# Which engine takes the remainder of the third and of the fourth turned probability tile, in a four-layer attention kernel

## The chip, the core and the metric

The kernel runs on one core of one Trainium2 chip. Its engines take their instructions in the order of the program, each from its own queue: TensorE (PE, with its weight loads as PEld), VectorE (DVE), ScalarE (ACT), GpSimd (POOL), and SyncE (SP), which here only issues DMAs. They meet at semaphores. The metric is the device time of one execution in microseconds. A matmul of a 128x128 weight with 512 columns is called a product here.

## The reference

Four layers are applied to x of shape (4, 512, 512), in float32. The third carries the change.

```python
x = x + _L0_xattn_ref(_layernorm(x), ctx, Wq, bq, Wk, bk)     # one head, probabilities times x
x = x + _L0_ffn_ref(_layernorm(x), weight, bias)              # ternary weights
x = x + _L1_xattn_ref(_layernorm(x), ctx, mask, Wq, Wk, Wv, Wo)
x = x + _L1_ffn_ref(_layernorm(x), w_gate, w_up, w_down)      # SwiGLU, 2 of 4 kept

# third layer: 16 query heads of 128, 8 key/value heads, each serves two query heads
q, k, v = text @ Wq, vision @ Wk, vision @ Wv
attn = softmax(q @ k.T / sqrt(128))                           # (512, 512) for a batch and a head
out = concat_heads(attn @ v) @ Wo
```

## The kernel before

The four batches are worked as two **pairs**; a pair goes through all four layers before the next begins. A float32 matrix A is kept as a rounded part and a **remainder**, A minus that part, and each matrix product is made of three products (rounded by rounded, and twice rounded by remainder). So most things take two steps after TensorE: ScalarE copies the rounded part out, and another engine subtracts to get the remainder.

In the third layer a pair runs 8 **groups** of two query heads, written g0 to g7. A group has 4 **heads** (b, h): batch b of the pair and head h of the group, in the order (0,0), (0,1), (1,0), (1,1). While a head is multiplied with the values, the scores of the head after it are made. One head of the program, by the names of its steps:

- `T` j: 4 transposes on TensorE turn column block j of the probabilities (512 x 128) and leave it in PSUM; ScalarE copies it, VectorE makes its remainder.
- `S` i: 3 products, the scores of row block i for the head ahead. VectorE adds the mask and takes the row minimum (L1157), ScalarE takes the exponential (L949).
- `RS` i: VectorE takes the reciprocal of the row sums (L1167), GpSimd multiplies the probabilities by it (L661). This is the **normalisation** of row block i. The numbers 0 to 3 make the "third" the one of i = 2.
- `TZ` q, q = 0, 1: for the head ahead, blocks 2 and 3 are not turned on TensorE but brought through memory. VectorE transposes in 32x32 blocks (L1182), SyncE stores the tile to DRAM (`blocks<-turned`) and loads it back turned (`area<-blocks`), as soon as the head in work has emptied its output bank.
- `TD` q: ScalarE copies the rounded part of a tile so brought (L972). `TL` q: its remainder, on VectorE for q = 0 (L1174) and on GpSimd for q = 1 (L679). These are "the third" and "the fourth probability tile".
- `PV` j: 3 products of the values with turned block j, in one PSUM bank over j. `PV` 2 waits for `TL` 0 and `PV` 3 for `TL` 1. After `PV` 3, ScalarE and VectorE take the result out.
- `Q`, `K`, `V`: projections of 12, 6 and 12 products (those of `V` half as wide). `Y` i: 6 products that multiply with Wo; VectorE adds the result to x (L1202). `WK`, `WV`, `WQ`, `WO`: splitting of a loaded weight, ScalarE first, then GpSimd (L672).

The order is written out by hand as one list, and every engine walks it and picks out its own steps. `head` gives the list of a head with six gaps g0 to g5 for the work between, and `group_order` fills the gaps. The steps of a head are, in this order: T0, S0, T1, S1, PV0, RS0, S2, PV1, RS1, TD0, S3, TD1, RS2, then gap 2, RS3, TL0, TL1, TZ0, TZ1, then gap 3 (a `Q`), PV2, PV3. The Q of a head is needed by S0 of the next head; its remainder (L1144) stands behind TZ1 on VectorE.

Groups 2 to 5 are a loop of two trips over an even and an odd group; g0, g1, g6 and g7 are written out. g7 turns all its blocks on TensorE. SyncE has one loop of three trips over two groups each. The line that a PE wait turns on is this one, for a brought tile:

```python
pe.wait_ge(turn_split[j - (NT - TURNED)], cnt.value(ring, n + 1))
```

Of the kernel before, what the change touches and what calls it, by code (L numbers as in the profile page):

```python
# [91 lines left out]
def first_layers_order(first):  # L92
# [8 lines left out]
    else:  # L101
# [9 lines left out]
        n[0][0][1], s[0][0][3], xt[1][2], n[0][0][2], n[0][0][3], xt[1][3], ("V", 1, 0), ("TZ", 0, 0), ("TZ", 0, 1),  # L111
# [161 lines left out]
TURNS = (GROUPS - 1) * 2 * HPG  # L273


def build(nc, x_in, xt_in, ctxt_in, mask_in, wqk0_in, bqk0_in, w0t_in, b0_in,
# [5 lines left out]
    with ExitStack() as es:  # L282
# [188 lines left out]
        def _(sp):  # L471
# [38 lines left out]
            def turn_blocks(pair, k, n):  # L510

                turns, heads = n + pair * TURNS, n + pair * GROUPS * HPG * 2
# [6 lines left out]
                for q in range(TURNED):  # L519
# [3 lines left out]
                                 blocks[k][q].rearrange("a q n -> q a n")).then_inc(turn_landed[q], 16)  # L523

            for pair in range(PAIRS):
# [47 lines left out]
                with sp.Fori(0, GROUPS // 2 - 1) as two:  # L573
                    split = sp.snap(two * W_TWO + w_base)
                    n = sp.snap(two * 8)
                    for k in range(3):
                        turn_blocks(pair, k % 2, n + k)
                    sp.wait_ge(w_split, split + 8)
                    stand(sp)
                    load_wo(two, 1)  # L580
                    sp.wait_ge(w_split, split + 9)
                    stand(sp)
                    load_qk(two + 1, 0)
                    load_v(two + 1)
                    for k in range(3, 7):
                        turn_blocks(pair, k % 2, n + k)
                    sp.wait_ge(w_split, split + 14)
                    stand(sp)
                    load_wo(two + 1, 0)
                    sp.wait_ge(w_split, split + 15)  # L590
                    stand(sp)
                    load_qk(two + 1, 1)
                    turn_blocks(pair, 1, n + 7)
                for k in range(3):
# [3 lines left out]
                turn_blocks(pair, 1, 3 * 8 + 3)  # L598
# [22 lines left out]
        def _(pool):  # L621
# [433 lines left out]
        def _(dve):  # L1055
# [24 lines left out]
            def steps(order, pair):  # L1080
                for e in order:
# [89 lines left out]
                    elif op == "TL" and e[1] == 0:  # L1171
                        hi, lo = across[0]
# [133 lines left out]
```

## Time and profile before

| | us |
|---|---|
| median of 3 runs | 1582.4 |
| lowest, highest | 1581.63, 1583.71 |
| the profiled execution, its device time | 1584.03 |
| its span in the profile | 1582.2 |
| granted TensorE clock, mean | 0.997 of 2.4 GHz |

The groups of pair 0 take the window from 92.8 to 553.8 us of the span, those of pair 1 the one from 875.6 to 1335.9 us. In a view of the profile an engine's row gives when a run of like instructions began and how long it took from there; in brackets stands how long the engine had been idle before it and what ended this.

### The profile page before, as it was taken

The numbers are of one execution on the slowest core, as the hardware profiler recorded it, in microseconds if no ns is written. First come the engines' busy times: TensorE is split into PE (matmuls) and PEld (weight loads), VectorE is DVE, ScalarE is ACT, GpSimd is POOL, SyncE is SP. The second block draws the span as 40 slices with busy tenths as digits, with TensorE's granted clock in tenths as the row PEclk, the third lists the DMA queues.
The fourth block names the chain that finished last, engine by engine and source line by source line (L and its number), as shares of the span: only waits on it lengthen the run. The fifth ranks groups of instructions, "written<-read, shape, count | busy, mean of one in ns | idle before, by whom it ended". The sixth has DMA issues, their size and how long they took to land.

```text
span 1582.2 us, 22807 instructions
## 1 busy us (share of the span) xinstructions
PE 1539.9 (97%) x7260; PEld 1257.2 (79%) x7260; DVE 1025.0 (65%) x2071; ACT 769.4 (49%) x1480; POOL 696.1 (44%) x624
## 2 busy tenths in 40 slices
PE   9989999999999999999999899999999999999998
PEld 7767887787878788888877678877878778888886
DVE  7867777777776463445567777776777675535534
ACT  6565565555555442232446655554555554332321
POOL 4534544444443263453444544443552451742632
PEclk9999999999999999999999999999999999999999
DMA  5013322332221120220230233322332210210201
GB/s 199 32 59 126 103 90 100 111 103 84 96 90 41 54 81 14 67 66 14 86 135 17 94 104 111 117 81 84 116 109 81 67 67 27 80 54 27 66 0 53
DMA packets 95343, 122.81 MB, mean 78 GB/s; under 512 B 5648, under 2 KB 63504, under 8 KB 95120
## 3 DMA queue, kind: packets, MB, share of 16 engines
q1 hardware_dynamic: 94960, 120.35, 23.1%
q8 instruction: 46, 0.75, 0.2%
q10 hardware_dynamic: 288, 1.31, 0.2%
q14 instruction: 49, 0.40, 0.1%
HBM read 88.08 MB, written 33.55 MB: 77 GB/s over the span
## 4 chain that ended last, share of the span: by engine, by line
PE 66%; POOL 12%; issue 8%; ACT 6%; DVE 6%; DMA 1%; POOLq 0%; DVEq 0%; ACTq 0%; SPq 0%
PE bank L719 44%; PE bank L905 10%; PE bank L868 7%; POOL area L672 4%; POOL prob L661 3%; POOL area L679 3%; PE bank L744 3%; ACT prob L949 2%; DVE prob L1157 1%; PE bank L738 1%; PE bank L827 1%; ACT xn L992 1%; ACT area L972 1%; DVE area L1064 1%; ACT area L967 1%
## 5 line engine op out<-in xcount | busy, mean ns | idle before, releaser
L719 PE MATMUL bank<-xt,area 128*128 128x512 f32 x2304 | 538.2, 390 | 1.8 <-DVE prob L1209 1.4
L719 PE MATMUL bank<-area 128*128 128x512 f32 (+1 forms) x2160 | 523.9, 380 | 3.7 <-DVE area L1064 1.4
L719 PEld LDWEIGHTS bank<-xt,area 128*128 128x128 f32 x2304 | 431.1, 188 | 92.3 <-DVE prob L1209 2.2
L719 PEld LDWEIGHTS bank<-area 128*128 128x128 f32 x2160 | 374.5, 190 | 71.8 <-DVE area L1064 2.3
L661 POOL TENSOR_SCALAR prob<-prob,srec,any_valid 128x512 f32<-128x512 f32 x256 | 213.2, 835 | 398.6 <-DVE srec L1167 395.5
L672 POOL TENSOR_TENSOR area<-raw,area 128x512 fp32r<-128x512 f32 (+2 forms) x136 | 222.3, 1643 | 155.7 <-ACT area L1030 155.2
L868 PE MATMUL bank<-area,v_all 128*128 128x512 f32 x768 | 224.5, 402 | 21.2 <-DVE area L1064 7.8
L1064 DVE TENSOR_TENSOR area<-bank,area 128x512 fp32r<-128x512 f32 x256 | 174.8, 689 | 95.9 <-ACT area L1003 42.9
L949 ACT ACTIVATE prob<-prob,smin 128x512 f32<-128x512 f32 x256 | 184.4, 720 | 75.7 <-DVE smin L1157 74.2
L683 POOL TENSOR_TENSOR area<-prob,area 128x512 fp32r<-128x512 f32 x64 | 110.8, 1763 | 237.6 <-ACT area L1045 237.6
L1209 DVE TENSOR_TENSOR prob<-bank,xn 128x512 f32<-128x512 f32 x64 | 44.3, 691 | 255.3 <-ACT xn L1034 252.8
L868 PEld LDWEIGHTS bank<-area,v_all 128*128 128x128 f32 x768 | 137.0, 188 | 70.9 <-POOL area L679 27.3
L1157 DVE CUSTOM_DVE_ANT_0 prob<-bank,mask_add 128x512 f32<-128x512 f32 x256 | 174.7, 685 | 23.1 <-PE bank L719 16.8
L905 PE MATMUL bank<-area 128*128 128x512 f32 x768 | 178.0, 390 | 0.8 <-POOL area L683 0.8
L905 PEld LDWEIGHTS bank<-area 128*128 128x128 f32 x768 | 143.9, 188 | 32.1 <-POOL area L683 2.1
L1202 DVE TENSOR_TENSOR x<-bank,x 128x512 f32<-128x512 f32 x192 | 128.8, 688 | 39.9 <-PE bank L719 22.5
L1182 DVE STREAM_TRANSPOSE turned<-prob 128x512 f32<-128x512 f32 x112 | 117.2, 1085 | 45.2 <-POOL prob L661 45.2
L1034 ACT ACTIVATE xn<-bank 128x512 f32<-128x512 f32 x64 | 38.2, 596 | 217.5 <-PE bank L719 217.5
L967 ACT ACTIVATE area<-bank 128x512 fp32r<-128x512 f32 x160 | 94.6, 596 | 95.9 <-PE bank L744 80.2
L1003 ACT ACTIVATE area<-bank 128x512 fp32r<-128x512 f32 x96 | 57.0, 594 | 135.9 <-PE bank L719 135.9
L1030 ACT ACTIVATE area<-raw 128x512 fp32r<-128x512 f32 (+2 forms) x136 | 100.0, 749 | 24.2 <-DMA raw<-in_L_ffn_w_gate_up 12.8
L1045 ACT ACTIVATE area<-prob 128x512 fp32r<-128x512 f32 x64 | 40.0, 633 | 100.7 <-DVE prob L1259 100.7
(86 smaller groups left out, 1350.1 us busy)
## 6 DMA issues: line engine op xcount, KB each, us to landing
blocks<-turned SPq DMA_DIRECT2D x112, 256.0 KB, 2.0
area<-blocks SPq DMA_DIRECT2D x112, 256.0 KB, 2.9
raw<-in_L_ffn_w_gate_up SPq DMA_DIRECT2D x32, 512.0 KB, 3.5
raw<-in_L_xattn_Wqk SPq DMA_DIRECT2D x16, 640.0 KB, 4.6
raw<-in_L_xattn_Wo SPq DMA_DIRECT2D x16, 512.0 KB, 3.6
raw<-in_L_ffn_w_down SPq DMA_DIRECT2D x16, 512.0 KB, 3.6
raw<-in_x_cols SPq DMA_DIRECT2D x8, 512.0 KB, 6.6
x<-in_x SPq DMA_DIRECT2D x4, 1024.0 KB, 8.1
```

Of the source, the lines that this page charges most:

```text
L661: pool.tensor_scalar(prob[:, u, i, :], prob[:, u, i, :], srec[:, u, i:i + 1], any_valid[:, b:b + 1], ALU.mult, ALU.mult).then_inc(norm_don ...
L672: pool.tensor_tensor(dst[1], src, dst[0].bitcast(F32), ALU.subtract)\
L683: pool.tensor_tensor(h_t[1][:, e[1], r], h_f[:, r, :], h_t[0][:, e[1], r].bitcast(F32), ALU.subtract).then_inc(h_split, 1)
L719: last = nc.tensor.matmul(dst, w, m, start=(k, i) == (0, 0), stop=(k, i) == (len(pairs) - 1, 2))
L868: last = nc.tensor.matmul(o_ps[:, :], w, m, start=(j, k) == (0, 0), stop=(j, k) == (NT - 1, 2))
L905: last = nc.tensor.matmul(bank[RINGS["yf"][at["yf"] % 4]][:, :], w, v, start=(k, m) == (0, 0), stop=(k, m) == (NR - 1, 2))
L949: nc.scalar.activation(prob[:, u, i, :], prob[:, u, i, :], ACT.Exp, bias=smin[:, u, i:i + 1], scale=-1.0, accum_out=ssum[:, u, i:i + 1]).t ...
L967: nc.scalar.activation(dst[0], src, ACT.Copy).then_inc(hi_done, 1)
L1064: V.tensor_tensor(dst[1], src, dst[0].bitcast(F32), ALU.subtract).then_inc(bump, amount)
L1157: V.tensor_tensor_reduce(out=prob[:, u, i, :], in0=score_ps[at["s"] % 2][:, :], in1=mask_add[:, b, :], scale=1.0, scalar=MIN_START, op0=AL ...
L1182: V.transpose(turned[q].rearrange("p (c i r) -> p c i r", c=4, i=NT), src)\
L1202: V.tensor_tensor(x[:, b, i, :], src, x[:, b, i, :], ALU.add).then_inc(taken[ring], 1)
```

## The change

Six edits, all in the third layer:

1. `TL` 0 goes from VectorE to GpSimd and stands behind RS2, ahead of gap 2 and of RS3. `TL` 1 goes from GpSimd to VectorE and stands where it was, behind RS3.
2. The first two heads of g0, (0,0) and (0,1), turn blocks 2 and 3 on TensorE as well. Their `TZ`, `TD`, `TL` and DMAs go, and 4 `T` for each pair of batches come; in these heads `Q` stands ahead of the next head's `TZ`.
3. In odd groups the first `Y` of batch 1 moves in head (0,0) from behind PV3 to ahead of RS3 (gap 2).
4. `WK` (and `WV` in odd groups) moves from the end of head (0,0) to behind S1 of head (0,1).
5. SyncE issues the loads of Wo, Wqk and Wv behind the blocks of the fourth head of a group, no longer ahead of them.
6. SyncE's loop has its first trip written out, since that one is shorter by two heads.

```diff
-        n[0][0][1], s[0][0][3], xt[1][2], n[0][0][2], n[0][0][3], xt[1][3], ("V", 1, 0), ("TZ", 0, 0), ("TZ", 0, 1),
+        n[0][0][1], s[0][0][3], xt[1][2], n[0][0][2], n[0][0][3], xt[1][3], ("V", 1, 0),
...
-    return [t[0], s[0], t[1], s[1], *g0, v[0], n[0], s[2], *g1, v[1], n[1], ("TD", 0), s[3], ("TD", 1), n[2], *g2,
-            n[3], ("TL", 0), ("TL", 1), *tz, *g3, v[2], *g4, v[3], *g5]
+    if not brought:
+        return [t[0], s[0], t[1], s[1], *g0, v[0], t[2], n[0], s[2], *g1, v[1], t[3], n[1], s[3], *g2, n[2], v[2], n[3],
+                *g3, *tz, v[3], *g4, *g5]
+    return [t[0], s[0], t[1], s[1], *g0, v[0], n[0], s[2], *g1, v[1], n[1], ("TD", 0), s[3], ("TD", 1), n[2], ("TL", 0), *g2,
+            n[3], ("TL", 1), *tz, *g3, v[2], *g4, v[3], *g5]
...
-    o = head(0, 0, (0, 1, odd), [], k1, v1[0], [("Q", 1, 0)], v1[1], [*yp[0], ("WK",), *wv])
-    o += head(0, 1, (1, 0, odd), [], yp[1], yp[2], [("Q", 1, 1)], [("WQ", 0)], [*yp[3], ("WO", 0)])
+    early, late = (yp[0], []) if odd else ([], yp[0])
+    o = head(0, 0, (0, 1, odd), [], k1, [*v1[0], *early], [("Q", 1, 0)], v1[1], late, not first, not first)
+    o += head(0, 1, (1, 0, odd), [("WK",), *wv], yp[1], yp[2], [("Q", 1, 1)], [("WQ", 0)], [*yp[3], ("WO", 0)], not first, True)
...
-                    elif op == "TL" and e[1] == 1:
-                        hi, lo = across[1]
-                        pool.wait_ge(hi_done, cnt.value("hi", made["turned", 1]))
-                        pool.tensor_tensor(lo, lo.bitcast(F32), hi.bitcast(F32), ALU.subtract).then_inc(turn_split[1], 1)
+                    elif op == "TL" and e[1] == 0:
+                        hi, lo = across[0]
+                        pool.wait_ge(hi_done, cnt.value("hi", made["turned", 0]))
+                        pool.tensor_tensor(lo, lo.bitcast(F32), hi.bitcast(F32), ALU.subtract).then_inc(turn_split[0], 1)
...
+                for k in range(2 if first else 0, 4):
+                    turn_blocks(pair, k % 2, n + k)
+                sp.wait_ge(w_split, split + 8)
+                stand(sp)
+                load_wo(two, 1)
+                sp.wait_ge(w_split, split + 9)
+                stand(sp)
+                load_qk(two + 1, 0)
+                load_v(two + 1)
+                for k in range(4, 8):
+                    turn_blocks(pair, k % 2, n + k)
```

GpSimd's queue in g1, from head (0,0) into head (1,0), before. `prob<-prob,srec` is a normalisation, `area<-area` a remainder of a brought tile, `area<-raw` the splitting of a weight.

```order
L661 TENSOR_SCALAR prob<-prob,srec,any_valid 128x512 x4
L679 TENSOR_TENSOR area<-area 128x512
L672 TENSOR_TENSOR area<-raw,area 128x256
L672 TENSOR_TENSOR area<-raw,area 128x512
L661 TENSOR_SCALAR prob<-prob,srec,any_valid 128x512 x4
L679 TENSOR_TENSOR area<-area 128x512
L672 TENSOR_TENSOR area<-raw,area 128x512 x3
```

The same stretch after the change:

```order
L690 TENSOR_TENSOR area<-area 128x512
L672 TENSOR_SCALAR prob<-prob,srec,any_valid 128x512
L683 TENSOR_TENSOR area<-raw,area 128x256
L683 TENSOR_TENSOR area<-raw,area 128x512
L672 TENSOR_SCALAR prob<-prob,srec,any_valid 128x512 x3
L690 TENSOR_TENSOR area<-area 128x512
L672 TENSOR_SCALAR prob<-prob,srec,any_valid 128x512
L683 TENSOR_TENSOR area<-raw,area 128x512 x3
```

The remainder now stands ahead of the fourth normalisation of its head, where it stood behind all four.

TensorE's queue in g0, head (0,0), before, from T1 to the end of the head. `ident,prob` are transposes of T, `area,v_all` the products of PV, `area 128x512` with 3 those of S, `xt,area` with 12 those of Q, 128x256 those of V.

```order
L744 MATMUL bank4<-ident,prob 128x4x32 x4
L719 MATMUL bank3<-area 128x512 x3
L868 MATMUL bank6<-area,v_all 128x512 x3
L719 MATMUL bank2<-area 128x512 x3
L868 MATMUL bank6<-area,v_all 128x512 x3
L719 MATMUL bank3<-area 128x512 x3
L719 MATMUL bank1<-xt,area 128x512 x12
L868 MATMUL bank6<-area,v_all 128x512 x3
L719 MATMUL bank5<-area 128x256 x12
L868 MATMUL bank6<-area,v_all 128x512 x3
```

The same stretch after the change:

```order
L755 MATMUL bank4<-ident,prob 128x4x32 x4
L730 MATMUL bank3<-area 128x512 x3
L879 MATMUL bank6<-area,v_all 128x512 x3
L755 MATMUL bank5<-ident,prob 128x4x32 x4
L730 MATMUL bank2<-area 128x512 x3
L879 MATMUL bank6<-area,v_all 128x512 x3
L755 MATMUL bank4<-ident,prob 128x4x32 x4
L730 MATMUL bank3<-area 128x512 x3
L879 MATMUL bank6<-area,v_all 128x512 x3
L730 MATMUL bank1<-xt,area 128x512 x12
L879 MATMUL bank6<-area,v_all 128x512 x3
L730 MATMUL bank5<-area 128x256 x12
```

Two T more stand in the row, and PV2 has moved ahead of Q.

## Rows read from the trace of the kernel before

**Rows 1.** The page: busy us of each engine, share of the span, instructions.

```profile
PE 1539.9 (97%) x7260; PEld 1257.2 (79%) x7260; DVE 1025.0 (65%) x2071; ACT 769.4 (49%) x1480; POOL 696.1 (44%) x624
```

**Rows 2.** The waits, whole span: us in total, times, longest.

```profile
PEld bank L868 <- POOL area L679: 27.3, 42, 1.4
```

**Rows 3.** Timeline of g3, head (0,0) into (0,1), TensorE: start, us, what.

```profile
262.59 0.97 PE L868 MATMUL bank<-area,v_all 128*128 128x512 f32 x3
264.48 0.97 PE L868 MATMUL bank<-area,v_all 128*128 128x512 f32 x3 [0.92 <-POOL area L679]
...
266.67 0.60 PE L744 MATMUL bank<-ident,prob 128*128 128x128 f32 x4
267.02 0.94 PE L719 MATMUL bank<-area 128*128 128x512 f32 x3
```

**Rows 4.** The same stretch, GpSimd.

```profile
260.23 1.62 POOL L661 TENSOR_SCALAR prob<-prob,srec,any_valid 128x512 f32<-128x512 f32 x2 [1.99 <-DVE srec L1167]
262.08 1.10 POOL L661 TENSOR_SCALAR prob<-prob,srec,any_valid 128x512 f32<-128x512 f32 x1 [0.23 <-DVE srec L1167]
263.15 1.28 POOL L679 TENSOR_TENSOR area<-area 128x512 fp32r<-128x512 f32 x1
```

**Rows 5.** The same stretch, VectorE.

```profile
261.84 0.69 DVE L1174 TENSOR_TENSOR area<-area 128x512 fp32r<-128x512 f32 x1
263.37 2.08 DVE L1182 STREAM_TRANSPOSE turned<-prob 128x512 f32<-128x512 f32 x2 [0.83 <-POOL prob L661]
```

**Rows 6.** Timelines of the fourth layer: VectorE with two SBUF inputs beside GpSimd.

```profile
637.79 0.78 DVE L1231 TENSOR_TENSOR xn<-prob 128x512 bf16<-128x512 f32 x1
...
635.61 2.42 POOL L672 TENSOR_TENSOR area<-raw,area 128x1024 fp32r<-128x1024 f32 x1
...
576.76 1.84 DVE L1231 TENSOR_TENSOR xn<-prob 128x512 bf16<-128x512 f32 x1
...
575.64 5.23 POOL L672 TENSOR_TENSOR area<-raw,area 128x1024 fp32r<-128x1024 f32 x2 [0.17 <-ACT area L1030]
```

**Rows 7.** Timeline of g3, head (1,0) into (1,1), TensorE.

```profile
290.56 1.96 PE L868 MATMUL bank<-area,v_all 128*128 128x512 f32 x6
...
294.10 0.94 PE L719 MATMUL bank<-area 128*128 128x512 f32 x3
...
296.02 0.85 PE L868 MATMUL bank<-area,v_all 128*128 128x512 f32 x3
```

**Rows 8.** The same stretch, GpSimd and VectorE.

```profile
287.49 2.74 POOL L661 TENSOR_SCALAR prob<-prob,srec,any_valid 128x512 f32<-128x512 f32 x3
...
288.89 0.69 DVE L1174 TENSOR_TENSOR area<-area 128x512 fp32r<-128x512 f32 x1
290.79 2.08 DVE L1182 STREAM_TRANSPOSE turned<-prob 128x512 f32<-128x512 f32 x2 [1.21 <-POOL prob L661]
292.80 0.65 DVE L1144 SCALAR_TENSOR_TENSOR area<-bank,area 128x512 fp32r<-128x512 f32 x1
...
295.01 0.69 DVE L1064 TENSOR_TENSOR area<-bank,area 128x512 fp32r<-128x512 f32 x1 [0.37 <-ACT area L967]
```

**Rows 9.** Timeline of g0, heads (0,0) and (0,1), TensorE.

```profile
96.84 0.93 PE L868 MATMUL bank<-area,v_all 128*128 128x512 f32 x3 [1.29 <-DVE area L1064]
...
104.10 0.95 PE L868 MATMUL bank<-area,v_all 128*128 128x512 f32 x3 [1.56 <-DVE area L1174]
...
117.29 0.96 PE L868 MATMUL bank<-area,v_all 128*128 128x512 f32 x3 [0.93 <-POOL area L679]
...
120.78 0.46 PE L868 MATMUL bank<-area,v_all 128*128 128x512 f32 x1
```

**Rows 10.** Timeline of g3, head (1,1): ScalarE's copy of both brought tiles, SyncE's loads of them.

```profile
300.23 1.14 ACT L972 ACTIVATE area<-area 128x512 fp32r<-128x512 f32 x2
...
294.21 1.18 SPq L522 DMA_DIRECT2D area<-blocks  x2
```

**Rows 11.** The page, DMA issues: KB, us from issue to landing.

```profile
area<-blocks SPq DMA_DIRECT2D x112, 256.0 KB, 2.9
```

More of the change, by code:

```diff
@@ L110, in first_layers_order, with head @@
         ("Q", 0, 0), ("LN", 1), ("V", 0, 0), s[0][0][0], s[0][0][1], ("Q", 0, 1), ("V", 0, 1), xt[1][0], n[0][0][0], s[0][0][2], xt[1][1],
-        n[0][0][1], s[0][0][3], xt[1][2], n[0][0][2], n[0][0][3], xt[1][3], ("V", 1, 0), ("TZ", 0, 0), ("TZ", 0, 1),
+        n[0][0][1], s[0][0][3], xt[1][2], n[0][0][2], n[0][0][3], xt[1][3], ("V", 1, 0),
     ]
-def head(b, h, ahead, g0, g1, g2, g3, g4, g5, turn=True):
+def head(b, h, ahead, g0, g1, g2, g3, g4, g5, brought, turn):
     *ahead, odd = ahead
-    t, v = [("T", b, h, j) for j in range(NT - TURNED)], [("PV", b, h, j, odd) for j in range(NT)]
+    t, v = [("T", b, h, j) for j in range(NT)], [("PV", b, h, j, odd) for j in range(NT)]
     s, n = [("S", *ahead, i) for i in range(NT)], [("RS", ahead[1], ahead[0], i) for i in range(NT)]
     tz = [("TZ", ahead[1], q) for q in range(TURNED)] if turn else []
-    return [t[0], s[0], t[1], s[1], *g0, v[0], n[0], s[2], *g1, v[1], n[1], ("TD", 0), s[3], ("TD", 1), n[2], *g2,
-            n[3], ("TL", 0), ("TL", 1), *tz, *g3, v[2], *g4, v[3], *g5]
+    if not brought:
[3 more added lines that the diff above has]
+            n[3], ("TL", 1), *tz, *g3, v[2], *g4, v[3], *g5]
 def group_order(first, odd, turn=True):
@@ L510, in turn_blocks @@
             def turn_blocks(pair, k, n):
-                turns, heads = n + pair * TURNS, n + pair * GROUPS * HPG * 2
+                turns, heads = n + (pair * BROUGHT - 2), n + pair * HEADS
                 for q in range(TURNED):
@@ L523, in turn_blocks, with two_groups @@
                                  blocks[k][q].rearrange("a q n -> q a n")).then_inc(turn_landed[q], 16)
+            def two_groups(pair, two, w_base, first):
+                split, n = two * W_TWO + w_base, two * 8
+                if not first:
+                    split, n = sp.snap(split), sp.snap(n)
+                for k in range(2 if first else 0, 4):
[9 more added lines that the diff above has]
+                    turn_blocks(pair, k % 2, n + k)
+                sp.wait_ge(w_split, split + 14)
+                stand(sp)
+                load_wo(two + 1, 0)
+                sp.wait_ge(w_split, split + 15)
+                stand(sp)
+                load_qk(two + 1, 1)
             for pair in range(PAIRS):
@@ L572, in _ @@
                 load_qk(0, 1)
[L573 to L594, printed above, removed]
+                two_groups(pair, 0, w_base, True)
+                with sp.Fori(1, GROUPS // 2 - 1) as two:
+                    two_groups(pair, two, w_base, False)
+                for k in range(4):
                     turn_blocks(pair, k % 2, 3 * 8 + k)
@@ L597, in _ @@
                 load_wo(GROUPS // 2 - 1, 1)
-                turn_blocks(pair, 1, 3 * 8 + 3)
                 fw = base + 4
@@ L1170, in steps @@
                         made["turned", e[1]] = at["hi"] + 1
[L1171 to L1174 removed]
+                    elif op == "TL" and e[1] == 1:
+                        hi, lo = across[1]
+                        dve.wait_ge(hi_done, cnt.value("hi", made["turned", 1]))
+                        V.tensor_tensor(lo, lo.bitcast(F32), hi.bitcast(F32), ALU.subtract).then_inc(turn_split[1], 1)
                     elif op == "TZ":
```

9 lines of the change are left out of this document (4 added, 5 removed).

## Prediction, made before the changed kernel ran

> **What bounds the kernel now.** TensorE: it is busy for 1539.9 of 1582.2 us, while VectorE is at 65% and GpSimd at 44% [rows 1]. So only what makes TensorE wait, or gives it work, moves the time. The view of the waits comes next, since there one can see who makes it wait: the weight loads of PV stood idle 27.3 us in 42 waits until GpSimd had made the remainder of the fourth brought tile [rows 2]. The timeline puts a size to one of them. In head (0,0) of an odd group PV2 begins at 262.59; three products take 0.69 us there, but PV3 begins at 264.48, when GpSimd's TL1 ends at 264.43 [rows 3, 4]. That is 1.1 to 1.2 us lost, once in each of 6 odd groups. In head (1,0) the same wait is 0.3 to 0.4 us, in 14 heads: its six products take 1.96 us, where three take 0.85 and three more should add 0.69 [rows 7]. About 1.1 x 6 + 0.3 x 14 = 11 us is what edits 1 and 3 can win at most in the brought heads. In the first two heads of g0 the waits are longer, 1.29, 1.56 and 0.93 us idle [rows 9], and some 5 us for each pair of batches by the starts of the matmuls.
>
> **Edit 1, the remainders change engines.** PV3's wait goes: TL1 is then a step of 0.69 us on VectorE instead of 1.28 us on GpSimd [rows 4, 5]. The question is what comes late next, and my answer is the DVE transposes. They need RS3, and RS3 now stands behind TL0 on GpSimd. GpSimd had no gap there to spare: RS2 ended at 261.85 and RS3 began at 262.08 [rows 4].
>
> Two instructions also get in each other's way. When VectorE runs an operation with two SBUF inputs while GpSimd works, one of them waits. At 637.79 the comparison of L1231 took 0.78 us and ended 0.54 us behind GpSimd's instruction (635.61 + 2.42); at 576.76 the same comparison met a GpSimd instruction in its middle and took 1.84 us [rows 6]. The other way round, RS3 took 1.10 us where the two before it took 0.81 each, and it ended 0.65 us after VectorE's remainder [rows 4, 5]. The new TL0 and TL1 fall on the same moment, and both have two SBUF inputs. The Trainium skill (SBUF — State Buffer, section Who interferes with whom) says that such a pair takes turns for whole instructions, by who comes first; by this rule edit 1 costs what is worked out next, without it the sum is that of the first rival. Rows 6 bear the rule out, for one kind of VectorE operation.
>
> Head (0,0) odd, step by step. TL0 on GpSimd runs from 261.85 to 263.13 (1.28). TL1 on VectorE is ready at about 262.1 and ends 0.55 behind it, 263.68. RS3 ends 0.65 later, 264.33. The transposes begin 0.19 later (263.18 to 263.37 in [rows 4, 5]), 264.52, and Q's remainder begins 2.01 after them and takes 0.65 (290.79 to 292.80, [rows 8]): it ends at 267.18. S0 of the next head needs it. TensorE itself would be there at 265.69: PV2 at 262.59 plus 1.37 for the Y that edit 3 puts in front, plus 1.38 for PV2 and PV3, plus 0.35 for T0. So it waits 1.5 us again, and S0 begins at about 267.2 where it began at 267.02 [rows 3]. One Y less on VectorE gives the 0.2 back before PV0. **Sum for this head: 0**, in place of the hoped 1.1.
>
> Head (1,0). RS2 ends at about 289.0 (three in 2.74 from 287.49, the last of them 1.10), VectorE's TL1 at 288.89 comes just ahead and holds GpSimd to about 289.45 [rows 8]. TL0 ends at 290.75, and PV2 begins 0.2 late (290.56 [rows 7]). RS3 ends at 291.5, the transposes begin at 291.7 instead of 290.79. Behind them on VectorE stand Q's remainder, that of PV3, a Y and then T0's remainder, at 2.01 + 3 x 0.59: it begins at 295.5 and ends at 296.2. It began at 295.01 after 0.37 of idle time [rows 8], so VectorE has little to absorb a delay of 0.9 with. S0 begins 0.3 late (294.4 for 294.10) and PV0 at 296.2 for 296.02 [rows 7]: **0.15 to 0.2 lost**.
>
> The other heads of an even and an odd group, by the same steps: (0,1) has S0 behind a Y and a WO, 0 to 0.2 lost; (1,1) even between 0.3 won (its own PV3 wait) and 0.15 lost; (0,0) even and (1,1) odd have V in the row, which hides the delay, 0. I take 0.5 lost for two groups, 3.0 us for six of those, and 0.4 for the two brought heads of g0 in both pairs: **+3.4 us**. Not held at all, the remainders would give the first rival's -8.4; with the delay passed on in full, see the second.
>
> **Edit 2, the first two heads.** It adds 4 T for a pair, at 0.35 us each (266.67 to 267.02 [rows 3]) 1.4 us, and takes off VectorE 4 transposes at 1.04 and 2 remainders, for 4 remainders. PV0's wait of 1.3 to 1.5 at 96.84 goes with the transposes in front of it, and PV2's at 104.10, whose tiles landed late, goes too [rows 9]. What is late next is the softmax: T2 and T3 stand in ScalarE's queue between the exponentials and in VectorE's between the minima. Followed through both heads, RS3 of (0,1) ends about 6 us behind S3 instead of 3.5, T0 of (1,0) waits 1.8 us for it, and PV0 of (1,0) waits 1.4 for VectorE, which has the transposes then. It would begin at 120.25 for 120.78 [rows 9]. **-0.5 a pair, -1.0 in all.** The ends are -3.6 a pair (all 5.0 of waiting gone, less 1.4) and +0.5.
>
> **Edits 3 to 6.** Y has the same cost in either place; its gain was tried in (0,0) above. WK behind S1 delays an exponential by 0.4 and, in odd groups, GpSimd's first normalisation by some 2 us, which catches up by RS2: 0, in the 0.2 of (0,1). The loads of weights now go behind the blocks of head (1,0). They are needed a head later, and land in time; the blocks themselves are issued before them. Head (1,1) has 2 us to spare: loads issued from 294.21, 2.9 to landing and 0.6 apart, against a copy at 300.23 [rows 10, 11]. A delay of 0.9 to 1.3 fits. 0.
>
> **Sum.** +3.4 - 1.0 = +2.4 us. Against the profiled execution, 1584.03, that gives 1586.4; this execution is 1.6 above the median of the runs, so for the median 1582.4 + 2.4 = **1584.8 us**.
>
> **Rivals.**
> - *The two remainders don't hold each other, and the waits really go.* Then RS3 ends at 263.9 in (0,0) and TensorE gains 0.44 there; 0.3 in each (1,0), 0.27 in (1,1), 0.1 in (0,1): 1.4 for two groups, 8.4 for six, with edit 2's 1.0 it is 9.4: 1573. For it: a remainder ran beside the end of RS2 unharmed. Against it: rows 6. With half of it, 1578. Chance 0.25 for this side, edit 2 at its better end counted in.
> - *The late transposes reach TensorE in full.* The point from which it decides is the slack before T0's remainder, 0.37 us on VectorE [rows 8]. If the delay is 1.3 in 6 of 8 heads and only 0.6 of it is absorbed up to PV0, 0.3 more is lost in each of 36 heads, less where V stands: +6 to +9 on the kernel before, 1589 to 1591. Chance 0.25.
> - *The blocks land too late.* It needs 2 us more, from the late stores and from 640 KB of weights on the same DMA engines. ScalarE would then stand at TD, with the last exponential behind it, about 1 us in 14 heads: 1596. Chance 0.07.
> - *The change does what it says and nothing follows*, since one wait stands for another everywhere: this is the forecast, with 0.43.
>
> **How the numbers follow.** This kernel's runs differ by 0.2%, 3.2 us, so that less than this can't be told from no change. The forecast of 1584.8 has 2.4 of these used, so a part of its case falls above 1585.6: faster 0.26, same 0.42, slower 0.32. The range from 1575 to 1591 takes in most of the first and second rival and leaves the third out.
>
> **What the new profile would show.** Right, if the waits of PV for the fourth tile's remainder are gone, VectorE's remainder of a brought tile takes 1.2 us or more in many heads, the transposes start about 1 us later behind RS2 than before, and TensorE waits at S0 for Q's remainder (L1155 then) and at PV0 for a T's. Edit 2 is right if T0 of (1,0) in g0 waits for a normalisation. Wrong, if the VectorE remainder still takes 0.69: then the time is below 1580. Wrong on the other side, if waits of ScalarE's TD for a DMA appear.

## The result, and the profile after

The changed kernel takes 1585.35 us in the median (16 runs, 1584.59 to 1587.61) against 1581.84 for the kernel before (16 runs beside it, 1579.27 to 1584.02). The ratio is 1.0025, with a 95% interval from 1.0017 to 1.0032: slower by 3.5 us, where 2.4 were forecast. The profiled execution took 1587.61, the longest of the 16; its span is 1585.8 us and its mean granted clock 0.998.

First the page's line of busy time, which answers to [rows 1]:

```profile
PE 1542.5 (97%) x7292; PEld 1261.7 (80%) x7292; DVE 1032.1 (65%) x2067; ACT 766.7 (48%) x1480; POOL 696.8 (44%) x620
```

TensorE is still the bound: 32 transposes more, 2.6 us more busy, and 1585.8 - 1542.5 = 43.3 us not busy for 42.3 before. VectorE has four instructions fewer and is 7.1 us longer busy: some of its instructions must take longer than before, which leads to the cause. The view of the waits, for TensorE's two rows, then for those who wait for GpSimd's normalisation (us in total, times, longest), answers to [rows 2]:

```profile
PE bank L730 <- DVE area L1155: 11.3, 20, 1.4
PE bank L755 <- POOL prob L672: 3.0, 4, 1.0
...
PEld bank L879 <- POOL area L690: 8.5, 20, 0.5
PEld bank L730 <- DVE area L1155: 6.2, 14, 1.5
...
DVE turned L1193 <- POOL prob L672: 66.8, 50, 2.1
```

The 27.3 us that PV waited for GpSimd's remainder are 8.5, and now at PV2. In their place stands a wait that the kernel before did not have: S0 of the next head for Q's remainder (L1155), up to 1.4 us long. The DVE transposes in front of that remainder (L1193) waited 66.8 us for the fourth normalisation, and 45.2 before. One such place, head (0,0) of g3, in the timelines of GpSimd, VectorE and TensorE (start, us, instruction, idle before it), answers to [rows 3 to 5]:

```profile
260.39 1.62 POOL L672 TENSOR_SCALAR prob<-prob,srec,any_valid 128x512 f32<-128x512 f32 x2 [1.94 <-DVE srec L1178]
261.98 1.29 POOL L690 TENSOR_TENSOR area<-area 128x512 fp32r<-128x512 f32 x1
263.25 1.21 POOL L672 TENSOR_SCALAR prob<-prob,srec,any_valid 128x512 f32<-128x512 f32 x1
...
262.22 1.59 DVE L1185 TENSOR_TENSOR area<-area 128x512 fp32r<-128x512 f32 x1
264.65 2.07 DVE L1193 STREAM_TRANSPOSE turned<-prob 128x512 f32<-128x512 f32 x2 [0.84 <-POOL prob L672]
266.66 0.64 DVE L1155 SCALAR_TENSOR_TENSOR area<-bank,area 128x512 fp32r<-128x512 f32 x1
...
264.07 1.53 PE L879 MATMUL bank<-area,v_all 128*128 128x512 f32 x6
265.43 0.60 PE L755 MATMUL bank<-ident,prob 128*128 128x128 f32 x4
267.43 0.95 PE L730 MATMUL bank<-area 128*128 128x512 f32 x3 [1.40 <-DVE area L1155]
```

PV2 and PV3 are one run of six now, so PV3 waits no more. But VectorE's remainder, ready at 262.22, took 1.59 us and ended at 263.81, 0.54 us after GpSimd's (261.98 + 1.29 = 263.27). GpSimd's RS3 then ended at 264.46, the transposes began at 264.65, Q's remainder ended at 267.30, and S0 began at 267.43 after 1.40 us of idle time. VectorE's remainder over the whole kernel, before (L1174) and after (L1185), as shortest, median and longest ns:

```profile
L1174 DVE TENSOR_TENSOR area<-area x56: 671/673/694, 103.4 to 1253.1; 128x512 fp32r<-128x512 f32 x56
```

```profile
L1185 DVE TENSOR_TENSOR area<-area x52: 672/945/1599, 126.1 to 1257.4; 128x512 fp32r<-128x512 f32 x52
```

So the same instruction takes anything from 0.67 to 1.60 us. When it comes first, the other one pays. In head (1,0) of g3 the two remainders meet in that order:

```profile
289.79 1.74 POOL L690 TENSOR_TENSOR area<-area 128x512 fp32r<-128x512 f32 x1
...
289.69 0.69 DVE L1185 TENSOR_TENSOR area<-area 128x512 fp32r<-128x512 f32 x1
```

VectorE ran from 289.69 to 290.38 undisturbed, GpSimd took 1.74 us instead of 1.29 and ended 1.15 us after VectorE.

The ends of the two instructions show what the hold is. In all 32 heads in which VectorE's remainder came second, it ended 0.54 to 0.55 us after GpSimd's, where it takes 0.67 by itself. In all 20 in which GpSimd's came second, that ended 1.15 to 1.16 us after VectorE's, where it takes 1.29 by itself. So the second instruction does nearly all of its work after the first has ended, whichever of the two it is; only 0.12 to 0.14 us of it is done before.

**Where the time went.** The table has the time in us from a group's first transpose on TensorE to the next group's first, from the traces. Odd is the mean of g3 and g5, even that of g2 and g6, each over both pairs. g4 comes behind the edge of the loop and stands apart, pair 0 and pair 1.

| kernel | g0 | g1 | odd | even | g4 |
|---|---|---|---|---|---|
| before | 51.44 | 54.96 | 55.04 | 54.04 | 58.25, 57.94 |
| after | 50.59 | 55.92 | 56.50 | 53.94 | 58.42, 56.02 |
| edit 1 alone | 52.48 | 55.72 | 56.17 | 53.93 | 56.08, 56.15 |
| without edit 1 | 50.69 | 54.29 | 54.40 | 54.14 | 56.61, 58.13 |
| the same, again | 50.66 | 54.27 | 54.37 | 54.12 | 57.90, 58.13 |
| edits 2, 4, 5, 6 | 50.65 | 55.03 | 55.04 | 54.12 | 56.35, 56.68 |
| edit 3 alone | 52.19 | 54.69 | 54.64 | 54.05 | 56.18, 56.47 |
| TL0 behind RS3 | 52.02 | 57.02 | 57.01 | 57.81 | 61.26, 61.64 |
| short TL1 | 50.14 | 54.38 | 54.79 | 53.27 | 57.24, 55.22 |
| Q ahead of TZ | 50.38 | 55.74 | 55.55 | 53.94 | 56.05, 55.84 |
| short TL0 | 49.87 | 53.57 | 53.64 | 52.95 | 54.97, 55.52 |
| both on VectorE | 49.83 | 54.06 | 54.33 | 52.99 | 57.46, 54.90 |
| both, TL0 early | 49.84 | 53.64 | 53.77 | 52.97 | 54.99, 55.19 |

From before to after, the odd groups lose: 2 x 0.96 for g1 and 4 x 1.46 for g3 and g5, 7.8 us. The even groups win 4 x 0.10 = 0.4 and g0 2 x 0.85 = 1.7. g4 won 1.75. 7.8 - 0.4 - 1.7 - 1.75 = +3.9, and all the rest -0.3, gives the 3.6 us between the spans.

**What g4 shows is TensorE's clock.** In every trace TensorE pauses in g4 in front of the first PV, and in some the granted clock then falls to half. These are stretches of the views by window, first of the kernel before in pair 0 and pair 1, then of the kernel after in the same pairs (window, its length, busy us of the engines, granted clock in full speeds, DMA share, GB/s):

```profile
314.28:317.69 3.41, 3.41 (x10) 2.67 (x9) 1.43 (x6) 1.11 (x4) 0.77 (x1) 0.50 0.00 0
1095.94:1099.34 3.40, 3.40 (x10) 2.62 (x9) 2.06 (x8) 1.63 (x4) 0.77 (x1) 0.50 0.00 0
...
314.52:317.93 3.41, 3.29 (x8) 2.61 (x9) 2.17 (x8) 1.64 (x4) 0.77 (x1) 0.50 0.01 2
1099.46:1103.00 3.54, 3.54 (x16) 2.94 (x17) 2.49 (x8) 2.14 (x6) 0.77 (x1) 1.00 0.00 0
```

For 3.41 us the clock is at its lower level, 1.2 GHz, and products start 0.427 us apart instead of 0.227: 8 to 10 of them, so 1.6 to 2.0 us. It fell in both pairs of the kernel before and in one of the kernel after, and this is about the 1.75. TensorE had stood idle for 2.25 us ahead of the fall in pair 0 before and for 2.58 us in pair 0 after, for 1.73 us in pair 1 after, where the clock stayed; but in the run without edit 1 pair 0 kept its clock through a longer pause (2.63 us from start to start) than pair 1 lost it in (2.58). Over the 13 traces it fell in 10 of 26 g4, in others of the table for both pairs in "the same, again" and "TL0 behind RS3", for pair 1 in "without edit 1" and for pair 0 in "short TL1" and "both on VectorE". The high g0 of "edit 1 alone" and "edit 3 alone" are the same thing: in one pair each the clock fell in g0 (53.16 for 51.80 in the other pair, and 53.24 for 51.14). So differences of up to 2 us in g4, and these two g0, say nothing of the edits.

It also bears on the medians. Ten of the 16 runs of the kernel after had a mean granted clock of 1.000, and they took 1585.2 us in the mean. Of the 56 runs of the kernel before that stood beside the experiments, on three chips, 17 had 1.000 and took 1580.5. At an equal clock the change thus costs about 4.7 us, as an estimate, and some 1.2 of it are hidden in the 3.5, since the clock fell more seldom in the kernel after. Whether the change has a part in that isn't shown: with Q ahead of the transposes 2 of 10 runs had 1.000.

### The profile page after: what moved, and what is told of

It is laid out like the page before. It is cut to its first block, busy times and chain, and to the rows that moved or that the text cites. A ratio compares the mean times of both kernels' runs of the same rounds, so it can differ in the third digit from the quotient of the medians.

```text
span 1585.8 us, 22737 instructions
## 1 busy us (share of the span) xinstructions
PE 1542.5 (97%) x7292; PEld 1261.7 (80%) x7292; DVE 1032.1 (65%) x2067; ACT 766.7 (48%) x1480; POOL 696.8 (44%) x620
## 4 chain that ended last, share of the span: by engine, by line
PE 65%; issue 11%; POOL 11%; DVE 8%; ACT 4%; POOLq 0%; DMA 0%; DVEq 0%; ACTq 0%
PE bank L730 44%; PE bank L916 10%; PE bank L879 6%; POOL prob L672 5%; POOL area L683 4%; PE bank L755 3%; DVE turned L1193 1%; PE bank L749 1%; PE bank L838 1%; ACT xn L1003 1%; DVE area L1155 1%; DVE area L1075 1%; DVE prob L1168 1%; POOL x L660 1%; DVE xn L1242 1%
## 5 line engine op out<-in xcount | busy, mean ns | idle before, releaser
L1075 DVE TENSOR_TENSOR area<-bank,area 128x512 fp32r<-128x512 f32 x264 | 179.5, 688 | 86.2 <-ACT area L1014 41.1
L879 PE MATMUL bank<-area,v_all 128*128 128x512 f32 x768 | 215.1, 397 | 8.1 <-DVE area L1075 7.3
L978 ACT ACTIVATE area<-bank 128x512 fp32r<-128x512 f32 x168 | 99.3, 595 | 117.9 <-PE bank L755 102.1
L1193 DVE STREAM_TRANSPOSE turned<-prob 128x512 f32<-128x512 f32 x104 | 108.6, 1082 | 66.9 <-POOL prob L672 66.8
L1014 ACT ACTIVATE area<-bank 128x512 fp32r<-128x512 f32 x96 | 57.0, 594 | 140.6 <-PE bank L730 140.6
L755 PEld LDWEIGHTS bank<-ident,prob 128*128 128x128 f32 x608 | 74.6, 140 | 25.8 <-POOL prob L672 5.1
```

Source lines behind the costliest of these rows:

```text
L755: last = nc.tensor.transpose(dst[:, i], src(i), ident[:, :])
L879: last = nc.tensor.matmul(o_ps[:, :], w, m, start=(j, k) == (0, 0), stop=(j, k) == (NT - 1, 2))
L1075: V.tensor_tensor(dst[1], src, dst[0].bitcast(F32), ALU.subtract).then_inc(bump, amount)
L1193: V.transpose(turned[q].rearrange("p (c i r) -> p c i r", c=4, i=NT), src)\
```

## The experiments

### Edit 1 alone

The kernel before, with nothing changed but the two remainders (the first piece is GpSimd's program; in VectorE's the same stands the other way round):

```diff
-                    elif op == "TL" and e[1] == 1:
-                        hi, lo = across[1]
-                        pool.wait_ge(hi_done, cnt.value("hi", made["turned", 1]))
-                        pool.tensor_tensor(lo, lo.bitcast(F32), hi.bitcast(F32), ALU.subtract).then_inc(turn_split[1], 1)
+                    elif op == "TL" and e[1] == 0:
+                        hi, lo = across[0]
+                        pool.wait_ge(hi_done, cnt.value("hi", made["turned", 0]))
+                        pool.tensor_tensor(lo, lo.bitcast(F32), hi.bitcast(F32), ALU.subtract).then_inc(turn_split[0], 1)
...
-    return [t[0], s[0], t[1], s[1], *g0, v[0], n[0], s[2], *g1, v[1], n[1], ("TD", 0), s[3], ("TD", 1), n[2], *g2,
-            n[3], ("TL", 0), ("TL", 1), *tz, *g3, v[2], *g4, v[3], *g5]
+    return [t[0], s[0], t[1], s[1], *g0, v[0], n[0], s[2], *g1, v[1], n[1], ("TD", 0), s[3], ("TD", 1), n[2], ("TL", 0), *g2,
+            n[3], ("TL", 1), *tz, *g3, v[2], *g4, v[3], *g5]
```

> The kernel before with edit 1 alone (TL0 on GpSimd behind RS2, TL1 on VectorE). Theory H: edit 1 trades PV3's wait for later transposes, and loses on balance; edits 2 and 3 win. Then this is slower than the changed kernel, which stands 3.5 us above before: by 1 us for the first heads and about 2 for the Y of head (0,0), so +4 to +8 on before, 1586 to 1590. In its trace TensorE waits at S0 of the head behind (0,0) odd and behind (1,0), and no longer 1.1 us at PV3. Rival R: the loss comes from the 4 T a pair and from the moved loads of edits 2, 5 and 6, edit 1 is neutral: within 1 us of before.

Measured: 1588.49 us against 1582.13, ratio 1.0039 (1.0025 to 1.0052), as expected. Edit 1 costs 6.2 us by itself. The two remainders in this kernel:

```profile
L1174 DVE TENSOR_TENSOR area<-area x56: 672/1474/1803, 103.0 to 1258.8; 128x512 fp32r<-128x512 f32 x56
```

```profile
L679 POOL TENSOR_TENSOR area<-area x56: 1278/1296/1807, 101.6 to 1258.4; 128x512 fp32r<-128x512 f32 x56
```

Here the median remainder on VectorE takes more than twice its 0.67 us. The rival by which they would not hold each other falls.

### All edits but the first

The kernel after, with both remainders where the kernel before has them (the last two lines are GpSimd's, and VectorE's are turned likewise). It ran twice, on two chips.

```diff
-    return [t[0], s[0], t[1], s[1], *g0, v[0], n[0], s[2], *g1, v[1], n[1], ("TD", 0), s[3], ("TD", 1), n[2], ("TL", 0), *g2,
-            n[3], ("TL", 1), *tz, *g3, v[2], *g4, v[3], *g5]
+    return [t[0], s[0], t[1], s[1], *g0, v[0], n[0], s[2], *g1, v[1], n[1], ("TD", 0), s[3], ("TD", 1), n[2], *g2,
+            n[3], ("TL", 0), ("TL", 1), *tz, *g3, v[2], *g4, v[3], *g5]
...
-                    elif op == "TL" and e[1] == 0:
+                    elif op == "TL" and e[1] == 1:
```

> The changed kernel with edit 1 undone (TL0 on VectorE, TL1 on GpSimd, both behind RS3), edits 2 to 6 kept. Theory H: it is faster than both. First heads -0.7 to -1 a pair; and with Y ahead of RS3 in head (0,0) odd, PV2 would begin at 263.96 in before's time and PV3 at 264.65, when GpSimd's TL1, 0.25 late through the Y on VectorE, ends at 264.7: the 1.1 us wait goes, and Q's remainder ends at 266.3, S0 at about 266.4 instead of 267.02: 0.6 to 0.7 us won in 6 odd groups. Sum -1.7 - 3.9 = -5.6: 1576 (1574 to 1579). Rival R: +3, like the changed kernel, 1585.

> The kernel without edit 1 once more, on the chip of the two that follow, to compare with them: 0.997 of before, about 4.5 us below it.

Measured: 1577.81 against 1582.13, ratio 0.9971 (0.9962 to 0.9981), and 1576.58 against 1582.16, ratio 0.9965 (0.9954 to 0.9975). So the other five edits win about 5 us, and edit 1 on top of them costs (1.0025 - 0.9968) x 1582 = 9.0 us. The row of VectorE's remainder in this kernel, with TL1 on GpSimd:

```profile
L1185 DVE TENSOR_TENSOR area<-area x52: 671/674/698, 126.3 to 1247.4; 128x512 fp32r<-128x512 f32 x52
```

### Edits 2, 4, 5 and 6

As the last, and the Y of batch 1 is back behind PV3:

```diff
-    early, late = (yp[0], []) if odd else ([], yp[0])
+    early, late = [], yp[0]
```

> The kernel before with edits 2, 4, 5 and 6, without 1 and 3. Theory H: only g0 moves, by the -0.9 and -0.6 us that it moved in the run without edit 1 (51.58 to 50.68 and 51.29 to 50.70), the odd groups stay at 55.0 as before: -1.5, 1580.6 (1579 to 1582). A rival that gives the gain of the run without edit 1 to the moved loads or to the moved WK has the odd groups at 54.4 here, 1577.

Measured: 1581.61 against 1582.05, ratio 0.9996 (0.9987 to 1.0005), within 0.2% of the kernel before. g0 is 0.79 shorter in each pair (51.44 to 50.65), and the other groups have their old length. So it is edit 3 that wins the rest, (0.9996 - 0.9968) x 1582 = 4.4 us beside the other four, and edits 1 and 3 together cost (1.0025 - 0.9996) x 1582 = 4.6 us.

### Edit 3 alone

The kernel before, with the Y of batch 1 ahead of RS3 in head (0,0) of odd groups:

```diff
-    o = head(0, 0, (0, 1, odd), [], k1, v1[0], [("Q", 1, 0)], v1[1], [*yp[0], ("WK",), *wv])
+    early, late = (yp[0], []) if odd else ([], yp[0])
+    o = head(0, 0, (0, 1, odd), [], k1, [*v1[0], *early], [("Q", 1, 0)], v1[1], [*late, ("WK",), *wv])
```

> The kernel before with edit 3 alone: in odd groups the first Y of batch 1 stands ahead of RS3 in head (0,0). Theory H: each of six odd groups goes from 55.0 to 54.4 us since PV3 comes when TL1 is done: -3.6 to -3.9, 1578.4 (1577 to 1580). Rival (the gain is that of edits 4 to 6): as before, 1582.

Measured: 1580.09 against 1582.05, ratio 0.9988 (0.9979 to 0.9997), -1.9 us where -3.6 to -3.9 were expected. Odd groups fall by 0.40, and with edit 4 as well by 0.66 (55.04 to 54.38), which is the size that was expected for edit 3 alone. Both have PV3's wait of (0,0) gone, and S0 of the next head waits about 0.5 us in its place. Without edit 4 PV0 of (0,1) also loses 0.2 to 0.3 us by the starts of the matmuls, and with it nothing. There WK stands at the end of (0,0), in ScalarE's and GpSimd's queues; that this is why PV0 is late is likely but was not tried by itself. The two edits are worth more together.

### TL0 behind RS3

The kernel after, with TL0 on GpSimd but behind RS3, so that it delays no normalisation:

```diff
-    return [t[0], s[0], t[1], s[1], *g0, v[0], n[0], s[2], *g1, v[1], n[1], ("TD", 0), s[3], ("TD", 1), n[2], ("TL", 0), *g2,
-            n[3], ("TL", 1), *tz, *g3, v[2], *g4, v[3], *g5]
+    return [t[0], s[0], t[1], s[1], *g0, v[0], n[0], s[2], *g1, v[1], n[1], ("TD", 0), s[3], ("TD", 1), n[2], *g2,
+            n[3], ("TL", 0), ("TL", 1), *tz, *g3, v[2], *g4, v[3], *g5]
```

> The changed kernel with TL0 still on GpSimd but behind RS3 again. Theory H (what costs is that RS3 and with it the transposes stand behind TL0): the transposes start on time and the waits at S0 go, but PV2, which needs TL0 now, waits as PV3 did and longer, 0.5 to 1.8 us in every brought head. Worked out from the trace of before, 5.4 us for an even and an odd group, 32 us for six of these: about 1612 (1600 to 1620). If the place of TL0 doesn't matter: 1585.

Measured, in two runs: 1617.08, ratio 1.0219 (1.0196 to 1.0243). TensorE's waits show for what:

```profile
PE bank L879 <- POOL area L690: 41.9, 52, 1.4
...
PEld bank L879 <- POOL area L690: 63.8, 52, 1.8
```

All 52 PV2 wait for GpSimd's remainder. Neither place on GpSimd is free: ahead of RS3 it delays the transposes, behind RS3 it delays PV2, which is needed one product group earlier than PV3 was.

### A short TL1, and a short TL0

Two kernels that take the length from one of the two instructions and leave its place: the kernel after with the remainder cut to 16 of 512 columns, on VectorE in the first, on GpSimd in the second.

```diff
-                        V.tensor_tensor(lo, lo.bitcast(F32), hi.bitcast(F32), ALU.subtract).then_inc(turn_split[1], 1)
+                        V.tensor_tensor(lo[:, 0:16], lo[:, 0:16].bitcast(F32), hi[:, 0:16].bitcast(F32), ALU.subtract).then_inc(turn_split[1], 1)
```

> The changed kernel with TL1 on VectorE cut to 16 of its 512 columns; the rest of that remainder is left out, so the products of PV3 use an unfinished remainder and the time is read for the waits alone. It leaves the order and all waits. Theory H with the hold (the two remainders take turns, so RS3 comes 0.4 us later than TL0 alone makes it): RS3 ends 0.4 earlier in most brought heads, the waits at S0 fall by 0.3 to 0.4 in five of eight heads: -4 to -8 on the changed kernel, 1577 to 1581. Rival without the hold (only TL0's 1.28 us ahead of RS3 counts): within 1 us of the changed kernel, 1585.

```diff
-                        pool.tensor_tensor(lo, lo.bitcast(F32), hi.bitcast(F32), ALU.subtract).then_inc(turn_split[0], 1)
+                        pool.tensor_tensor(lo[:, 0:16], lo[:, 0:16].bitcast(F32), hi[:, 0:16].bitcast(F32), ALU.subtract).then_inc(turn_split[0], 1)
```

> The changed kernel with TL0 on GpSimd cut to 16 of its 512 columns; the rest of that remainder is left out, so PV2's products use an unfinished one. RS3 then meets only TL1 on VectorE, as it met TL0 before. Theory H: the queue on GpSimd ahead of RS3 goes and with it every wait that edit 1 brought, PV3's wait stays gone: two groups at about 107.6 us, -12 on the changed kernel, 1573 (1570 to 1577). A rival by which only the hold between the two remainders cost has the same as the run with the short TL1, 1571.7; one by which PE loses at the first heads has 1585.

Measured: with a short TL1 1571.69, ratio 0.9934 (0.9919 to 0.9949); with a short TL0 1563.95, ratio 0.9892 (0.9877 to 0.9907). The short instruction on VectorE in the first:

```profile
L1185 DVE TENSOR_TENSOR area<-area x52: 154/427/1082, 126.3 to 1242.0; 128x16 fp32r<-128x16 f32 x52
```

Sixteen columns take 0.15 us undisturbed and up to 1.08 beside GpSimd. So what is lost is the wait for the other's instruction and has little to do with one's own length. By the ratios the first kernel is 14.4 us faster than the kernel after and the second 21.0: the first loses the hold between the two remainders (and 0.5 us of VectorE's time a head), the second also what TL0 puts ahead of RS3. Both times are far below what was expected (1577 to 1581, and 1570 to 1577). The groups say why: an even group falls to 53.27 and 52.95, where I had seen no more than 0.5 to win in it. The section on the prediction comes back to that.

### Q ahead of the transposes

The kernel after, with Q in front of TZ on every engine, so that its remainder no longer waits for RS3 and the transposes:

```diff
-            n[3], ("TL", 1), *tz, *g3, v[2], *g4, v[3], *g5]
+            n[3], ("TL", 1), *g3, *tz, v[2], *g4, v[3], *g5]
```

> The changed kernel with Q's remainder ahead of the transposes on VectorE in the brought heads. Theory H: VectorE waits for RS3 there, so Q's remainder fits into idle time; the waits at S0 go, but T0's remainder still stands behind the transposes, so part of it comes back as a wait at PV0: 0.5 won behind (0,0) odd, 0.3 behind each (1,0), 0.15 elsewhere, 1.4 for two groups, -8: 1577 (1574 to 1583). If the waits at S0 were not due to the transposes: 1585 or more.

Measured: 1582.45, ratio 1.0004 (0.9995 to 1.0013): by the ratios (1.0025 - 1.0004) x 1582 = 3.3 us faster than the kernel after, where 8 were expected. The waits of S0 for L1155 are gone from TensorE's list. At its top stands another:

```profile
PE bank L879 <- DVE area L1075: 15.1, 26, 1.8
```

That is PV waiting for the remainder of T, 15.1 us in 26 times, for 7.3 us in the kernel after. By the starts of the matmuls PV0 of (0,1) waits 1.14 us in odd groups. So "S0 waits because Q's remainder stands behind the transposes" names only a part of the cause: of the 8 us expected, 3.3 came with the new place. The transposes are late as before, and for the rest only the result that TensorE awaits has changed, T0's remainder for Q's.

### Both remainders on VectorE

The kernel after with GpSimd freed of them: TL0 and TL1 both on VectorE, first behind RS3 in the list, then with TL0 ahead of gap 2 as in the change.

```diff
-                    elif op == "TL" and e[1] == 0:
-                        hi, lo = across[0]
-                        pool.wait_ge(hi_done, cnt.value("hi", made["turned", 0]))
-                        pool.tensor_tensor(lo, lo.bitcast(F32), hi.bitcast(F32), ALU.subtract).then_inc(turn_split[0], 1)
...
-                    elif op == "TL" and e[1] == 1:
-                        hi, lo = across[1]
-                        dve.wait_ge(hi_done, cnt.value("hi", made["turned", 1]))
-                        V.tensor_tensor(lo, lo.bitcast(F32), hi.bitcast(F32), ALU.subtract).then_inc(turn_split[1], 1)
+                    elif op == "TL":
+                        hi, lo = across[e[1]]
+                        dve.wait_ge(hi_done, cnt.value("hi", made["turned", e[1]]))
+                        V.tensor_tensor(lo, lo.bitcast(F32), hi.bitcast(F32), ALU.subtract).then_inc(turn_split[e[1]], 1)
```

> The changed kernel with both remainders on VectorE, TL0 and TL1 in a row behind RS3 in the list. Theory H: TL1 is ready 0.7 us earlier than on GpSimd, so PV3's waits of 0.3 in (1,0) and (1,1) go; the second remainder holds or is held by RS3 once, so VectorE comes to the transposes 0.3 us late, which adds 0.3 at S0 behind (0,0) odd and nothing where VectorE has slack. -0.5 for two groups, -3 on the run without edit 1, 1575 to 1577 beside its 1578. If the hold costs more than that (as it did in the changed kernel, where TL0 ran on GpSimd), it is no faster than the run without edit 1.

> As the run before, but TL0 on VectorE stands behind RS2's reciprocal, where VectorE was idle for 0.8 us in (0,0) odd. Theory H: TL0 holds RS2 instead of RS3, RS2 has little slack, so RS3 ends within 0.2 us of before in odd (0,0), and 0.4 later in (1,0), where VectorE isn't idle there. 0 to -3 on the run without edit 1, 1575 to 1578, not clearly better than the run before.

Measured: 1565.91, ratio 0.9905 (0.9891 to 0.9919), and 1564.93, ratio 0.9896 (0.9881 to 0.9911). Both beat the kernel before and the kernel after, by 1.0% and 1.3%. The two can't be told apart by these intervals. Expected were 1575 to 1577 and 1575 to 1578. The second, in head (0,0) of g3 again, GpSimd, VectorE and TensorE:

```profile
255.75 1.96 POOL L672 TENSOR_SCALAR prob<-prob,srec,any_valid 128x512 f32<-128x512 f32 x2 [1.97 <-DVE srec L1174]
257.91 1.06 POOL L672 TENSOR_SCALAR prob<-prob,srec,any_valid 128x512 f32<-128x512 f32 x1 [0.20 <-DVE srec L1174]
...
256.35 0.72 DVE L1181 TENSOR_TENSOR area<-area 128x512 fp32r<-128x512 f32 x1
...
257.66 0.67 DVE L1181 TENSOR_TENSOR area<-area 128x512 fp32r<-128x512 f32 x1
259.17 2.06 DVE L1189 STREAM_TRANSPOSE turned<-prob 128x512 f32<-128x512 f32 x2 [0.84 <-POOL prob L672]
...
259.43 1.52 PE L875 MATMUL bank<-area,v_all 128*128 128x512 f32 x6
260.79 0.60 PE L751 MATMUL bank<-ident,prob 128*128 128x128 f32 x4
261.93 0.95 PE L726 MATMUL bank<-area 128*128 128x512 f32 x3 [0.54 <-DVE area L1151]
```

and its remainders over the kernel:

```profile
L1181 DVE TENSOR_TENSOR area<-area x104: 664/674/1141, 125.2 to 1231.8; 128x512 fp32r<-128x512 f32 x104
```

Two remainders take VectorE 1.39 us in this head, 0.20 less than TL1 alone takes it in the kernel after. RS2 ends at 257.71 (RS1 and RS2 take 1.96 us in all for 1.62, held by TL0), and RS3 follows it after 0.20 us and ends 1.26 us behind RS2, where it ended 2.45 us behind it in the kernel after (262.01 to 264.46). The transposes begin 0.26 us before PV2 instead of 0.58 after it. TensorE stands idle for 0.54 ahead of S0.

## Why the prediction was right, and where it was not

**The waits that go.** "About 1.1 x 6 + 0.3 x 14 = 11 us is what edits 1 and 3 can win at most" was too low. I took the waits' sizes from two heads, (0,0) and (1,0), and counted no wait in (0,1) and (1,1), where PV2 and PV3 stand as one run of six products in the timeline, with no idle time shown. But the length of such a run tells. These are the PV2 and PV3 of (0,1), (1,0) and (1,1) in g2 of the kernel before:

```profile
224.59 1.75 PE L868 MATMUL bank<-area,v_all 128*128 128x512 f32 x6
...
238.03 1.96 PE L868 MATMUL bank<-area,v_all 128*128 128x512 f32 x6
...
250.31 1.92 PE L868 MATMUL bank<-area,v_all 128*128 128x512 f32 x6
```

Six products without a wait take 1.52 us (the row at 259.43 of the kernel with both on VectorE), so 0.23, 0.44 and 0.40 us are waits. By the starts of the matmuls, with 0.227 us for a product, an odd group loses 1.21 + 0.15 in (0,0), 0.22 in (0,1) and 0.42 in (1,0), 2.0 us in all, and an even one 0.22 in (0,1), 0.43 in (1,0) and 0.39 in (1,1), 1.04 us. That is 3.0 for two groups and 18 for six such, not 11. Four runs came out 5 to 10 us below their expected ranges, the short TL1, the short TL0 and both kernels with the remainders on VectorE, and these 7 us are most of the reason: with both on VectorE an even group fell from 54.04 to 52.97, and 1.04 us of waits is what there was in it.

**The hold.** Right, in mechanism and size. Forecast: VectorE's TL1 ends 0.55 us behind GpSimd's TL0; measured 0.54. By this rule of the Trainium skill (SBUF — State Buffer, section Who interferes with whom) the two take turns for whole instructions, by who comes first; this kernel agrees at both ends: TL1 took 1.59 us when it came second and 0.69 when it came first. In 20 of the 52 heads, though, VectorE was first, and there GpSimd paid, 1.72 to 1.77 us for 1.29, with RS3 behind it.

**Head (0,0) of an odd group.** The chain, TL0 to TL1 to RS3 to TZ to Q's remainder, came out to 0.05 us at each step, once its start is moved. The forecast had RS2 end at 261.85 and S0 at 267.2. Measured, RS2 ended 9.07 us after the group's start, for 8.41 before. S0 of the head's own start had waited 0.65 us (0.27 in the other pair) for the Q's remainder of the group before it. This delay I had not carried over from the head behind. S0 of (0,1) then came at 14.49 us after the group's start, for 13.58 before and 13.8 forecast. "Sum for this head: 0" measures +0.3 without that carried delay and up to +0.9 with it.

**The other heads.** "I take 0.5 lost for two groups" was mis-sized. S0 behind (0,1) and behind (1,0) wait 0.43 us each in an odd group, and PV2 0.2 to 0.3, all of it new. An odd group lost 1.46 (g1 0.96), an even one won 0.10, since its three PV3 waits of 1.04 us paid for the same new waits. The 3.0 forecast for twelve groups stand against 7.8 - 0.4 = 7.4 in the ten outside g4. The spans differ by less than that because the two g4 took 1.75 us less in this trace, by a fall of the clock that was missing. By the medians of the runs, edits 1 and 3 together cost 4.6 us, give or take 1.9 from the two intervals, where +3.4 were forecast. The clock is a part of the difference to the 7.4 from the groups: beside the runs of edits 2, 4, 5 and 6 with the same granted clock of 0.999, the kernel after took 1586.65 us in the mean (5 runs) for 1581.29 (3 runs), which is 5.4. The profiled execution, the longest of its 16, is likely another part (its odd groups took 56.69 us in pair 0 and 56.31 in pair 1). The rest is not settled.

**Edit 2.** Forecast -0.5 a pair; g0 is 0.78 shorter without edit 1 and 0.85 with it. TensorE's rows in g0, which answer to [rows 9]:

```profile
115.91 0.66 PE L755 MATMUL bank<-ident,prob 128*128 128x128 f32 x4 [1.01 <-POOL prob L672]
...
119.45 0.94 PE L879 MATMUL bank<-area,v_all 128*128 128x512 f32 x3 [1.05 <-DVE area L1075]
```

T0 of (1,0) waits for a normalisation and PV0 for VectorE, as said. By the starts, they lose 1.17 and 1.22 us, not 1.8 and 1.4. The 0.4 for edit 1 in g0 did not come: 50.59 with it, 50.67 without.

**Edits 3 to 6 at nothing.** Right for edit 1 beside them, wrong for themselves. Edit 3 is worth 1.9 us on the kernel before and 4.4 us beside edits 2, 4, 5 and 6, and edit 1 takes this away. No wait of ScalarE for a brought tile's DMA appeared; the loads of tiles took 3.1 us to landing, for 2.9 [rows 11]. So the rival of late blocks falls.

**The rivals.** The first, no hold, is refuted by the row 672/945/1599. The second, late transposes in full, is what the odd groups show and the even ones do not; its time, 1589 to 1591, did not come. It should have been worked out by kind of group, and had its decision point in the wrong place: not the 0.37 us before T0's remainder, but how late Q's remainder is for S0.

**The sum.** +3.4 for edits 1 and 3 measures +4.6, and -1.0 for the rest measures -0.6 (its interval, -2.1 to +0.8, holds both; by the two g0 it is -1.6): +2.4 forecast, +3.5 measured. Since the forecast lay 0.8 us below the bound of 0.2%, this 1.1 put the result into the case "slower by over 0.2%", to which I had given 0.32. The path was right, hold, late transposes, wait at S0; that the number came so near is partly luck. The waits that go were counted 7 us too small and the new ones in the other heads too small as well, and these two errors pull in opposite directions. And at an equal clock the cost is about 4.7 us, twice the forecast.

## What to carry to other kernels

An instruction that is moved to an idle engine can cost the neighbour more than it frees: here a subtraction that costs VectorE 0.67 us and GpSimd 1.29 was best left off GpSimd altogether, although VectorE was at 65% and GpSimd at 44%, since VectorE's two-input subtraction and GpSimd's work took turns, and the chain behind it (normalisation, transposes, Q's remainder) is serial. Before a change is sized by the waits that it removes, add up all of them from the starts of the bounding engine's instructions: those hidden inside runs of like instructions made most of the 7 of 18 us that were missed here. If moving a result forward mostly changes which result is awaited, as with Q, the engine's queue is what is late. And before a few microseconds are read from two traces, the granted clock of the same stretch belongs beside them.

## What was not expected of the hardware

- A VectorE subtraction of 16 columns took 154 ns alone and up to 1082 ns beside GpSimd's, so the hold does not shrink with the held instruction.
- GpSimd's normalisation, which has one wide input, is held in the same way: in all 56 meetings in the kernel before it ended 0.64 to 0.66 us after VectorE's remainder, and it takes 0.77 by itself. That it takes only 1.06 us in most of them is because the remainder was at its end (0.42 us left) when the normalisation began.
- The clock fell in 10 of the 26 traced g4, for 3.41 us each time, and in one kernel's two traces both ways for the same pair (56.61 us without the fall, 57.90 with it), while the other groups of this layer agreed within about 0.1.
